# Graph attention: TensorE's semaphores raised by a drain behind the products instead of by the last product

**Profile.** The page is one execution under the profiler, slowest core; times in us unless marked ns, Lnnn a source line. Parts: engine busy times, 40 slices in busy tenths (PEclk is TensorE's granted clock), DMA queues, the critical chain, the costliest instruction groups (busy, mean ns, idle before and its releaser), DMA issues. The chain is left out here.

```text
span 3409.7 us, 68169 instructions
## 1 busy us (share of the span) xinstructions
PE 2204.7 (65%) x14712; PEld 1756.9 (52%) x14713; DVE 2003.0 (59%) x5388; ACT 1171.3 (34%) x3674; POOL 1996.8 (59%) x2306
## 2 busy tenths in 40 slices
PE   5566887886566666666666666466666666666630
PEld 3434777775455555555555533255555555555520
DVE  5554222223577777777777643367777777777666
ACT  1000333332244444444444422134444444444331
POOL 3600111113777777777777344677777777777736
PEclk6655888887577767767777655567777777776755
DMA  7798000002444444444444400344444444444611
GB/s 219 226 262 244 27 25 26 26 25 71 130 129 128 127 127 128 128 127 129 127 128 127 50 29 34 121 129 129 129 130 128 128 128 129 129 128 132 101 27 54
DMA packets 276100, 385.26 MB, mean 113 GB/s; under 512 B 121804, under 2 KB 207772, under 8 KB 275676
## 3 DMA queue, kind: packets, MB, share of 16 engines
q0 software_dynamic: 80768, 220.05, 23.5%
q1 hardware_dynamic: 145628, 163.04, 15.4%
q10 hardware_dynamic: 49536, 0.55, 0.8%
HBM read 360.42 MB, written 23.02 MB: 112 GB/s over the span
## 5 line engine op out<-in xcount | busy, mean ns | idle before, releaser
L1351 POOL DMA_INDIRECT wide<-kv,a_source x1664 | 1654.4, 994 | 513.5 <-issue 473.0
L1385 PE MATMUL psum<-wide,a_hot 128*128 128x136 f32 x3328 | 743.5, 382 | 241.0 <-DVE acc L1580 234.9
L1374 PE MATMUL psum<-wide,a_hot_t 128*128 x4992 | 652.7, 272 | 347.3 <-DVE a_hot_t L1489 189.0
L1385 PEld LDWEIGHTS psum<-wide,a_hot 128*128 128x128 f32 x3328 | 620.5, 267 | 316.5 <-DVE acc L1580 216.5
L1374 PEld LDWEIGHTS psum<-wide,a_hot_t 128*128 128x128 bf16 x4992 | 497.6, 110 | 499.0 <-issue 396.8
L1447 ACT ACTIVATE a_hot<-iota_n,a_spot 128x128 f32<-128x128 f32 x1664 | 530.1, 390 | 592.7 <-PE psum L1385 585.4
L1580 DVE TENSOR_TENSOR acc<-acc,psum 128x136 f32 x1664 | 487.9, 293 | 386.8 <-issue 105.6
L1497 DVE TENSOR_TENSOR a_product<-psum,wide 128x512 f32<-128x512 f32 x416 | 285.7, 687 | 261.1 <-DMA wide<-kv,a_source 217.9
L1451 ACT ACTIVATE a_hot<-a_hot,ones 128x512 f32<-128x512 f32 x416 | 300.2, 722 | 13.5
L1500 DVE TENSOR_REDUCE a_score<-a_product 128x16 f32<-128x512 f32 x416 | 286.2, 688 | 14.3
L1557 DVE TENSOR_TENSOR wide<-wide 128x512 f32<-128x512 f32 x416 | 283.0, 680 | 0.1
(11 more groups left out here) (262 smaller groups left out, 2221.2 us busy)
## 6 DMA issues: line engine op xcount, KB each, us to landing
acc<-in_edge_attr SPq DMA_DIRECT2D x344, 192.0 KB, 3.5
a_place<-places SPq DMA_DIRECT2D x104, 512.0 KB
wide<-kv,a_source POOLq DMA_INDIRECT x1664, 2.8
kv<-acc SPq DMA_DIRECT2D x49, 128.0 KB
kv<-p_pairs SPq DMA_DIRECT2D x49, 128.0 KB
c_node<-drec ACTq DMA_DIRECT2D x344, 1.5 KB
a_cut<-breaks SPq DMA_DIRECT2D x208, 8.1 KB
acc<-in_x SPq DMA_DIRECT2D x49, 64.0 KB, 1.8
```

Of the source, the lines that this page charges most:

```text
L1351: pool.indirect_dma_start(out=ring[:, at.b, n, :], out_offset=None, in_=kv[:, :], in_offset=bass.IndirectOffsetOnAxis(ap=source[at.b][:, n ...
L1374: last = pe.matmul(query_out(q)[:, t, :], hot_t[:, b, q * QUAD + t, :], rows, start=(s == 0), stop=(s == SPLIT - 1), skip_group_check=True)
L1385: last = pe.matmul(sum_out(q, t), hot[q % 2][:, t, :], ring[:, (at.b + back) % 2, q * QUAD + t, LEAD:KV], start=True, stop=True, skip_grou ...
```

**Timings so far.**

| what | value |
|---|---|
| time, median of 3 | 3414.18 us (3411.63 to 3416.7) |
| profiled execution, its own time | 3411.42 us |
| span of its profile | 3409.7 us |
| TensorE products, busy | 2204.7 us (65%) |
| TensorE weight loads, busy | 1756.9 us (52%) |
| VectorE busy | 2003.0 us (59%) |
| ScalarE busy | 1171.3 us (34%) |
| GpSimd busy | 1996.8 us (59%) |
| TensorE granted clock, mean | 0.697 of full speed |

**Reference program.**

```python
def _tconv(x, src, dst, ea, Wq, bq, Wk, bk, Wv, bv, We, Ws, bs):
    n = x.shape[0]
    q = (x @ Wq + bq).reshape(n, H, C)
    k = (x @ Wk + bk).reshape(n, H, C)
    v = (x @ Wv + bv).reshape(n, H, C)
    e = (ea @ We).reshape(-1, H, C)
    kj = k[src] + e
    alpha = jnp.einsum('ehc,ehc->eh', q[dst], kj) / jnp.sqrt(jnp.float32(C))
    amax = jax.ops.segment_max(alpha, dst, num_segments=n)
    ex = jnp.exp(alpha - amax[dst])
    denom = jax.ops.segment_sum(ex, dst, num_segments=n)
    w = ex / (denom[dst] + 1e-16)
    msg = (v[src] + e) * w[:, :, None]
    out = jax.ops.segment_sum(msg, dst, num_segments=n).reshape(n, D)
    return out + x @ Ws + bs
```

**Modification.** The increments of `query_ps`, `summed` and `link_ps` are taken off the last product of each step and put on a drain of TensorE that is issued right behind it. That is eight drains for queries, eight for sums and four for links in each group. The products and their operands stay as they are.

```diff
--- before.py
+++ after.py
@@ -1373,7 +1373,7 @@
                         rows = q3[:, bass.ds(held[q % 2 * QUAD + t], 1), s, :].rearrange("p a c -> p (a c)")
                         last = pe.matmul(query_out(q)[:, t, :], hot_t[:, b, q * QUAD + t, :], rows, start=(s == 0),
                                          stop=(s == SPLIT - 1), skip_group_check=True)
-                last.then_inc(query_ps, 1)
+                pe.drain().then_inc(query_ps, 1)
 
             def sums(at, back, q):
                 at.wait(hot_there, QUADS, q + 1 - QUADS * back)
@@ -1384,7 +1384,7 @@
                         at.wait(added, G, (q - 1) * QUAD + 1 - G * back)
                     last = pe.matmul(sum_out(q, t), hot[q % 2][:, t, :], ring[:, (at.b + back) % 2, q * QUAD + t, LEAD:KV],
                                      start=True, stop=True, skip_group_check=True)
-                last.then_inc(summed, 1)
+                pe.drain().then_inc(summed, 1)
 
             def turn_scores(at, b):
                 at.wait(linked, LINKS, SUMMED - LINKS)
@@ -1421,13 +1421,17 @@
                     if at.has(back):
                         sums(at, back, q)
                     if s == 0 and linking:
-                        turn_scores(at, b).then_inc(link_ps, 1)
+                        turn_scores(at, b)
+                        pe.drain().then_inc(link_ps, 1)
                     if s == 1 and linking:
-                        take_ends(at, b).then_inc(link_ps, 1)
+                        take_ends(at, b)
+                        pe.drain().then_inc(link_ps, 1)
                     if s == 2 and linking:
-                        spread_enters(at).then_inc(link_ps, 1)
+                        spread_enters(at)
+                        pe.drain().then_inc(link_ps, 1)
                     if s == 3 and linking:
-                        turn_below(at).then_inc(link_ps, 1)
+                        turn_below(at)
+                        pe.drain().then_inc(link_ps, 1)
 
             queries(Turn(pe, 0), 0, 0)
             turns_of(pe, step)
```

**Estimate beforehand.** The prediction took GpSimd's gathers to bound the attention stages, with slack swallowing the drains in mid-stage. Adding about 4 us for the stage tails (3 to 8 us) to 3414.2 us gave 3418 us, range 3408 to 3440.

**Outcome.** Change in run time: +4.6%.

The kernel after the change takes 3572.9 us (median of 8 runs, 3566.97 to 3583.19) against 3414.84 us before: ratio 1.0465, 95% interval 1.0452 to 1.0477; the medians differ by 158 us. The forecast was 3418 us.

A forecast was written before the change was run, and what follows sets the result against it.

The forecast's parts named there:

- GpSimd's gathers bound the attention stages: In both attention stages 1664 gathers at 1.30 us each, 5.2 us a quad, 2168 us in all, set the pace, not TensorE.
- Some 2.5 drains add at most 0.95 us to TensorE's 3.4 us of a quad's 5.2: In each attention quad, drains bounded at 0.27 to 0.38 us each fit into TensorE's slack beneath the gathers.
- Weight loads can no longer run ahead: On TensorE, weight loads can no longer start early past the point of each signal, now a drain; no separate size given.
- The tails of the stages pay 3 to 8 us: After each stage's last gather, drains delay 14 quads of sums by 0.1 to 0.3 us each, over 2 stages.
- a drain signals no later: Strongest rival: drains signal no later than the product's own route, tails unchanged, 3414 us; no chance of its own given.
- The bad case, a ring that fills: Drains make VectorE's additions lag until the ring fills: 0.1 us for each of 416 quads, 3456 us; slower overall 0.37.

**Why the prediction was wrong.**

The main cause: with drains behind queries, sums and links together, TensorE stops after every batch, and these stops and a clock that stays at its lower level fill it up, so that it, and no longer GpSimd, sets the pace. A quad (four tiles of 128 edges) took 5.2 us before, at the pace of GpSimd's gathers. After, it takes (1681.9 + 640.2) / 416 = 5.58 us by the same gathers and the time between them. From 900 to 1700 us TensorE is busy 598.15 of 800 us, so it has products for 4.17 us of a quad and stands still for the other 1.41, nearly always in pieces of at most 1.5 us (one was 3.1). That is 0.37 us more for each of 416 quads, 154 us, the growth of the profiled span. With all drains kept but a third of the query products left out, about 0.57 us a quad, the kernel took 3444.3 us against 3417.0 before and 3572.9 with the change as it is, at an equally low clock (0.54 in that stretch against 0.56).

- **GpSimd's gathers bound the attention stages**: right for the kernel before (5.2 us a quad, VectorE waiting 217.9 us for gathered rows), and still so while drains stood behind the sums alone (3415.5 us) or the queries alone (3419.4 us). It failed for all three kinds together: GpSimd's wait for the sums rose from 33.9 to 148.6 us.
- **Some 2.5 drains add at most 0.95 us to TensorE's 3.4 us of a quad's 5.2**: this is the step that failed, in both terms. First, the drain was bounded by the product that it empties. The bare stops stay within that bound: 0.32 us behind the queries, 0.42 behind the sums and 0.21 at each of the four links in eight quads make an estimate of 0.85 us a quad. But a drain also stops the sequencer, so that its reads of the next window numbers (0.59 us each, five in a group of eight quads) stand behind it, where they used to run under the products. Such a stop lasts 1.2 to 1.4 us, a bare one 0.2 to 0.45, and the idle time is 1.41 us a quad and not 0.95. With four of the five reads moved ahead of the drain the kernel took 3474.0 us: about 100 of the 158 us. Second, the 3.4 us left out the links, was a mean over two clock levels and was taken as fixed. At the lower level (1.2 GHz, half the full clock) twelve query products take 1.70 us and eight sum passes 2.17, at the upper (2.4 GHz) 0.86 and 1.18. The granted clock from 900 to 1700 us fell from 0.72 to 0.56, and the products of a quad, links included, rose from 547.06 / 800 x 5.21 = 3.56 us to 4.17. So it was not 3.4 + 0.95 = 4.35 us but 4.17 + 1.41 = 5.58.
- **The clock, for which the prediction has no term**: before the change, batches ran into one another and the clock rose after such a stretch (a batch of queries and one of sums back to back at the lower clock, and the next two at the upper); with a stop behind each batch it stays at 0.50 for most of the stage, although TensorE is busier. With drains behind the sums alone the clock of that stretch was 0.68, behind the queries alone 0.70: the stops took it down together, far more than either set did. Extra products in place of drains, 2080 of them with no stop, came with 0.78 and cost nothing (3414.5 us). The Trainium skill, "TensorE: Matmul & The Clock Gate", section "A second HAM failure mode: psum-queue depth-cycling", tells of a kernel whose short idle times between groups of matmuls make its clock swing between the two levels. This trace agrees that short stops go with a low clock, 0.56 against 0.72, though here the clock mostly stays down. The share of the clock in the loss is worked out and not run apart: no kernel here had all the stops and the clock of the kernel before. With that clock's 3.56 us of products, 1.41 us of stops would make 4.97 us a quad, under the gathers' 5.2; with the lower clock's 4.17 us they pass it. By this estimate neither the stops nor the clock alone would have been enough. That the stops count by themselves was run: with the reads moved ahead the clock was 0.56 as well, and the loss fell by nearly two thirds.
- **"Weight loads can no longer run ahead"**: right. Before, the first weight load of a query batch started at 1209.32 us, while the sums ran until 1209.71; after, it comes behind the stop (idle 1.50 us, then 1259.40 us, with the first product at 1259.41). The Trainium skill, "TensorE: Matmul & The Clock Gate", section "Architectural detail: the array is 16× 32×32, not 1× 128×128", says that TensorE pulls weight loads ahead of products in flight; the rows before agree.
- **The tails of the stages pay 3 to 8 us**: wrong, though small. From the last gather to the end of the kernel it was 178.4 us before and 178.5 us after; in the first stage, from the last gather to the end of the last sums, 53.1 and 54.2.
- **The rivals that the prediction named**: That a drain signals no later and the kernel stays at 3414 us looks in the wrong place, as signals were not what cost: with all drains kept and the signals back on the products the kernel still took 3563.3 us, so the later signal is worth about 0.3%. The bad case, a ring that fills, did come, at four times its size: 0.1 us a quad was assumed, 0.37 measured. But it was not VectorE's additions that lagged and filled it; TensorE's sums came late, and VectorE waited for them.

**What to carry to other kernels.**

A drain of TensorE is not priced by the product that it empties alone: count the work of the sequencer that used to hide beneath products (here stops of 1.2 us and more in place of 0.4), and ask whether the clock will stay as high once the batches are kept apart. Take TensorE's time in a step at its lower clock, with every product counted, before calling the rest slack: 4.17 us of products in 5.2 left 1.0 us, not 1.8. And drains that are free behind the sums alone and behind the queries alone can cost 4.65% together with those behind the links, once another engine becomes the bound.

**What was unexpected of the hardware.**

- A TensorE that was busy for longer got less clock. From 900 to 1700 us, busy 598 of 800 us in pieces gave 0.56, where 547 us in longer runs gave 0.72. (Part of the 598 us is the lower clock itself.) With a third of the query products left out and all drains kept it had less work than before and still only 0.54.
- More work came with more clock: 2080 more products, without a stop, added only 89 us to TensorE's busy time (2204.7 to 2293.7 us), and the mean clock of the run went from 0.70 to 0.74.
- The stop behind a drain is short and steady, 0.2 to 0.45 us ahead of the next product; with a read of the window numbers behind it, it is 1.2 to 1.4 us.
